# Straight-line VectorE code for the state-space layers, and ScalarE's share in combining the experts

### Which function is being tuned?

```python
x = x + 0.5 * ffn(layernorm(x))
x = x + attn(layernorm(x))          # two state-space layers and a final norm
x = x + 0.5 * ffn(layernorm(x))

# ffn, its end: each token's two expert rows are weighted and added
y_flat = ye[flat_e, minimum(pos, C - 1)] * valid[:, None]
y = (y_flat.reshape(T, K, D) * w[..., None]).sum(axis=1)

# one state-space layer, its core: 256 channels with 16 states each
dA = exp(dt[..., None] * A)
dBu = (dt * xc)[..., None] * Bm[:, :, None, :]
h = dA_t * h + dBu_t                # for each of the 512 steps
y = einsum('ben,bn->be', h, C_t)
```

### What does the change do?

VectorE's program for the layers is written out for all 32 units instead of looping; the other engines keep their loops. In combining, ScalarE multiplies the second expert's rows by their weights in place, and signals `scaled`; VectorE weights and adds the first expert's rows tile by tile as before, then waits for `scaled` and adds the whole second half in one instruction of 1024 elements in a partition. ScalarE's part of the combination is written out too, and it applies the norm of a group after it has scaled the next one.

```diff
-                            for k in range(2):
-                                for t in range(GT):
-                                    tile = bass.ds(g * GT + t, 1)
-                                    src = X[:, tile, :] if k == 0 else xo[:, par, t:t + 1, :]
-                                    ins = nc.vector.scalar_tensor_tensor(
-                                        xo[:, par, t:t + 1, :], yk[:, par, k, t:t + 1, :],
-                                        gate_wt[:, tile, k], src, ALU.mult, ALU.add)
-                                ch.step(ins)
-                                ch.wait()
+                            for t in range(GT):
+                                tile = bass.ds(g * GT + t, 1)
+                                ins = nc.vector.scalar_tensor_tensor(
+                                    xo[:, par, t:t + 1, :], yk[:, par, 0, t:t + 1, :],
+                                    gate_wt[:, tile, 0], X[:, tile, :], ALU.mult, ALU.add)
+                            ch.step(ins)
+                            ch.wait()
+                            dve.wait_ge(scaled, g + 1)
+                            ch.step(nc.vector.tensor_tensor(xo[:, par], xo[:, par], yk[:, par, 1], ALU.add))
+                            ch.wait()
...
+                    def scale_second(g, par):
+
+                        act.wait_ge(y_loaded[par], 32 * (g // 2) + 32)
+                        for t in range(GT):
+                            k = g * GT + t
+                            ins = nc.scalar.activation(yk[:, par, 1, t, :], yk[:, par, 1, t, :], ACT.Identity,
+                                                       scale=gate_wt[:, k, 1:2])
+                        ins.then_inc(scaled, 1)
+
+                    def layer_norm(g, par):
+                        act.wait_ge(group_scalars, 8 + 4 * g + 4)
+                        act.wait_ge(ln_stored[par], 16 * (g // 2) + 16)
+                        for t in range(GT):
+                            ins = nc.scalar.activation(xln[:, par, t, :], xo[:, par, t, :], ACT.Identity,
+                                                       bias=gnmr[:, par, t:t + 1],
+                                                       scale=grstd[:, par, t:t + 1])
+                        ins.then_inc(ln_ready, 1)
+                        act.wait_ge(ln_ready, 2 + g + 1)
+                        act.dma_start(ln_v[g], xln[:, par]).then_inc(ln_stored[par], 16)
...
+                    for g in range(NG):
+                        scale_second(g, g % 2)
+                        if ln_dst is not None and g >= 1:
+                            layer_norm(g - 1, (g - 1) % 2)
+                    if ln_dst is not None:
+                        layer_norm(NG - 1, (NG - 1) % 2)
...
                 start(pieces)
-                units(dve.Fori, body)
+                for u in range(NU):
+                    body(u, u % 2, u // NSEQ)
                 gate(NU - 1, 1)
```

More of the change, by code:

```diff
@@ L791, in emit_moe @@
         summed = sem("summed")
+        scaled = sem("scaled")
         out_stored = [sem("out_stored0"), sem("out_stored1")]
@@ L883, in _ @@
                                 ch.wait()
-                    @block.scalar
-                    def _(act):
+                @block.scalar
+                def _(act):
+                    def scale_second(g, par):
[16 more added lines that the diff above has]
+                    if ln_dst is not None:
                         act.sem_inc(ln_ready, 2)
```

### What did one profiled run look like?

The page is one execution under the profiler, slowest core; times in us unless marked ns, Lnnn a source line. Parts: engine busy times, 40 slices in busy tenths (PEclk is TensorE's granted clock), DMA queues, the critical chain, the costliest instruction groups (busy, mean ns, idle before and its releaser), DMA issues. The chain is left out here.

```text
span 2984.2 us, 42447 instructions
## 1 busy us (share of the span) xinstructions
PE 2134.4 (72%) x11440; PEld 1512.6 (51%) x11440; DVE 2158.0 (72%) x3886; ACT 1583.2 (53%) x2423; POOL 2292.2 (77%) x1431
## 2 busy tenths in 40 slices
PE   2319999138888888888888878888788422199990
PEld 2206777115555555555555555555555422177770
DVE  6622222529999999999999999999999788312214
ACT  2313333247677776777777677676776244133330
POOL 3764666419999999999999999999999637646661
PEclk9999999668999999999999998999989755599995
DMA  8524444536665556665566655565555422034445
GB/s 310 192 75 115 111 110 106 163 114 172 179 174 175 177 172 181 177 176 178 170 183 176 180 165 169 176 175 173 171 168 178 129 96 88 26 101 110 108 98 175
DMA packets 330645, 452.90 MB, mean 152 GB/s; under 512 B 47585, under 2 KB 171154, under 8 KB 328289
## 3 DMA queue, kind: packets, MB, share of 16 engines
q1 hardware_dynamic: 297120, 420.75, 48.4%
q0 software_dynamic: 30720, 24.63, 3.1%
q10 hardware_dynamic: 2688, 6.29, 0.6%
HBM read 375.18 MB, written 88.83 MB: 155 GB/s over the span
## 5 line engine op out<-in xcount | busy, mean ns | idle before, releaser
L1501 POOL TENSOR_TENSOR Hst<-Hst,Cb 128x1024 f32<-128x1024 f32 x512 | 1197.7, 2365 | 29.5 <-DVE Hst L1430 23.6
L1430 DVE TENSOR_TENSOR_SCAN Hst<-dA,DBX 128x512 f32<-128x512 f32 x768 | 892.5, 1205 | 8.8 <-ACT dA L1361 8.8
L1633 PE MATMUL Y_a<-ident,Hst 128*128 128x128 f32 x4096 | 545.9, 288 | 95.8 <-POOL Hst L1501 95.5
L780 POOL DMA_INDIRECT y_rows<-ye,rows_out x320 | 392.6, 1227 | 260.4 <-DVE ye L754 180.1
L1633 PEld LDWEIGHTS Y_a<-ident,Hst 128*128 128x128 f32 x4096 | 486.4, 148 | 197.0 <-POOL Hst L1501 116.9
L1424 DVE TENSOR_TENSOR DBX<-DTX,Bb 128x512 f32<-128x512 f32 x768 | 489.5, 685 | 44.7 <-ACT DTX L1310 32.1
L1361 ACT ACTIVATE dA<-dt,lt 128x511 f32<-128x511 f32 x768 | 488.9, 709 | 12.0 <-ACT dblT L1275 10.8
L725 ACT ACTIVATE hT<-H,b 128x615 f32<-128x615 f32 x256 | 198.1, 774 | 386.4 <-PE H L705 384.3
L568 POOL DMA_INDIRECT xe_slots<-xn,sidx x256 | 256.1, 1000 | 175.6 <-issue 118.6
L1317 ACT ACTIVATE DBX<-dt,lt 128x512 f32<-128x512 f32 x256 | 177.1, 692 | 295.6 <-DVE Hst L1430 295.6
L741 DVE COPY xeT<-XT 128x615 f32<-128x615 f32 x64 | 51.1, 799 | 372.0 <-PE XT L677 372.0
(11 more groups left out here) (150 smaller groups left out, 2696.5 us busy)
## 6 DMA issues: line engine op xcount, KB each, us to landing
Cb<-bc_rows SPq DMA_DIRECT2D x512, 256.0 KB, 3.8
Bb<-bc_rows SPq DMA_DIRECT2D x384, 256.0 KB, 3.4
w<-in_w SPq DMA_DIRECT2D x128, 256.0 KB, 4.0
Bs<-bc_rows SPq DMA_DIRECT2D x128, 256.0 KB, 5.3
xe_slots<-empty SPq DMA_DIRECT2D x10, 1983.4 KB, 18.3
xe<-xe_slots SPq DMA_DIRECT2D x64, 258.0 KB
yk<-y_rows SPq DMA_DIRECT2D x32, 512.0 KB, 5.3
y_rows<-zeros SPq DMA_DIRECT2D x8, 1024.0 KB, 8.6
```

The source lines that it names most:

```text
L780: nc.gpsimd.indirect_dma_start(out=y_rows, in_=ye[0:n, q, s, :], in_offset=None, out_offset=bass.IndirectOffsetOnAxis(ap=rows_out[0:n, q, ...
L1430: v_.tensor_tensor_scan(H[:, n % RH, h, :], dA[:, m % RA, h, :], DBX[:, h, :], 0.0, ALU.mult, ALU.add).then_inc(scanned, 1)
L1501: g_.tensor_tensor(H[:, n % RH], H[:, n % RH], Cb[:, s, :].unsqueeze(1).to_broadcast([P, EH, L]), ALU.mult).then_inc(h_times_c, 1)
L1633: ins = mm(Y[:, t, h * P:(h + 1) * P], H[:, n % RH, h, t * P:(t + 1) * P], ident[:], is_transpose=True, start=False, stop=(n == NST - 1 an ...
```

### What were the times without the change?

| what | before |
|---|---|
| median of 3 runs | 2985.54 us |
| the profiled execution, its span | 2985.98 us, 2984.2 us |
| VectorE busy | 2158.0 us (72%), 3886 instructions |
| GpSimd busy | 2292.2 us (77%) |
| ScalarE busy | 1583.2 us (53%) |
| TensorE busy | 2134.4 us (72%) |
| stretch 1000 to 1300 us (first layer): VectorE, GpSimd, TensorE busy | 298.08, 287.70, 248.98 us |
| stretch 1900 to 2200 us (second layer): VectorE, GpSimd, TensorE busy | 290.92, 280.11, 251.26 us |
| first combination, VectorE from first to last instruction | 557.59 to 616.12 us |
| last combination, first VectorE instruction | 2936.07 us |

### What happened to the run time?

Faster: a run takes 0.85% less time than it did.

The kernel takes 2958.73 us after the change (median of 6 runs, 2957.26 to 2960.89), against 2984.49 us before (6 runs, 2980.55 to 2987.49, the three of the prediction among them). The ratio is 0.9915, with a 95% interval from 0.9903 to 0.9928: 25.8 us faster, where 16 were forecast, and just outside the range on its low side.

What follows compares the result with a forecast made beforehand. VectorE was taken to set the pace in the layers. Gains of 12 us there, 4 and 1 in the two combinations, less 1 for handshakes, gave 2985.5 - 16 = 2969.5 us, between 2961 and 2979.

Steps and rivals of the forecast that it cites:

- 12 for the layers: Layers: straight-line code on VectorE removes the issue gaps at five jumps back, gaining 11 to 12.6 us.
- 4 for the first combination: First combination: a group goes from 7.3 us to about 6.8, 4 us gained in all.
- 1 for the last: Last combination: 3.2 + 1.2 us of scaling and adding after a load replace 2.2 + 2.2, 0 to 2 us gained.
- less 1 for handshakes: Whole change: new handshakes cost 1 us, taken off the summed gain of 17 us.
- the price of the loop: Layers: 12.6 us of VectorE's issue in five pieces of up to 2.9 us, matched to five jumps back.
- ScalarE's price in the last combination: Last combination: ScalarE's scaling needs 0.40 us for a tile, 3.2 us for a group.
- The strongest rival: Layers: fetching straight-line code costs 2.5 us in each of twelve stretches, adding 30 us; about 2998 us, slower's chance 0.05.

### Why was the prediction wrong: right in direction and mechanism, short by 10 us?

The forecast of 16 us was a sum of four terms: 12 for the layers, 4 for the first combination, 1 for the last, less 1 for handshakes. The profiled executions show 15.4, 5.9 and 5.5 us, and no separate cost of handshakes. The largest miss is the last combination, the next the layers.

**The main cause of the gain, in the layers, was named rightly.** VectorE paces the layers, and 12.6 us of its time went into five jumps back of the second layer's loop. With only VectorE's layers written out, and the old combination, the kernel took 2967.6 us against 2984.7, and the stage of the layers fell from 1692.5 to 1677.1 us. That is the larger part of the gain; the two combinations bring the other 11.4 us of the profile, and by the medians 8.8 us.

**Why only the second loop's jumps cost, the prediction left open.** It is where the loop lies in the program. Both loops have 318 instructions, and a block of the fetched program has 128. The first loop touched three blocks and its jumps were free; the second touched four and waited about 2.5 us at each jump, with 30 instruction packets in 600 us against 1 in 520. With only the new combination, whose code is 28 instructions shorter, both loops had moved onto four blocks: ten gaps, 26.6 us, and 2994.3 us, slower than before. With 67 idle increments in front, which put each of them onto three blocks, the same kernel had no gap and took 2963.6 us. 30.7 us hang on the place alone. That the place decides is shown; where exactly the edges lie, and how many blocks are held, is inferred from which loops wait and from the packets.

The Trainium skill, Runtime: NRT & Kernel Launch, section "Instruction fetch mechanics", says that an engine holds 32 KiB of its program in two lines of 16 KiB, refilled in sequence, and that a jump whose target is no longer held stalls for a fetch. This case's traces agree with the stall (2.2 to 3.2 us). They differ on the step of the refill: VectorE's packets here are 8 KB and come singly, one for each 128 instructions, and there the measurement decides. On what is held they show no difference. Two lines of 256 instructions with an edge 193 to 209 past a multiple of 256 would sort the six loops just as well. The five packets in each turn of a waiting loop speak for the smaller step, four blocks touched and one fetched ahead, but no run here separates the two rules.

**First step that failed: the price of the loop was taken from its jumps only (12.6 us at most).** The unit itself is dearer in a loop: 52.51 us against 52.38 written out, for 24 units 3.1 us. The kernel before had both kinds, so this could have been read from it ahead of the run. The difference sits at one place: the gap of a scan that waits for ScalarE's powers is 0.32 us in a loop and 0.19 outside, 30 waits and 8.8 us becoming 5.8. The loop's code has register instructions for its wait values (167 of its 318, where a unit written out has none), which is the likely cause; it was not tried apart from the loop. The five units with a jump are 13.1 us longer together than their neighbours. 13.1 + 3.1 us, less 0.9 us of a longer wait for TensorE at the end of the layers (3.7 before, 4.5 after), gives the 15.4 us to a tenth; the prediction had 12. That last wait is not a cost of straight-line code: it is 3.7 or 4.5 us in kernels of either kind.

**Second step that failed: ScalarE's price in the last combination, and so the gain there (1 us forecast, 5.5 in the profile).** The prediction took 0.40 us a tile from the norm's instruction, which reads a bias and a scale for each partition, so that ScalarE's 3.2 us would replace VectorE's 2.2 and eat the gain. The scaling reads only a scale and takes 0.305 us, 2.44 a group; it also starts 0.3 us before VectorE, so it is done when VectorE's first pass is. With a bias of zeros added, the same instruction took 0.40 us, which shows that the operand makes the difference. With the scaling as it is, a group is summed in 3.5 us and not 4.5, and as each load waits for the group two before it, that shortens every round. How much of the 5.5 us is due to this stays open: the same code took 38.8, 39.5 and 42.1 us in three kernels, with the loads landing at different times, against 44.3 and 45.0 for the old code. Nor was ScalarE's price all that was off: with the bias added, so at the very price the prediction used, a group took 4.2 us and the last combination 42.1, still 2.9 us under the 45.0 before. The prediction counted both engines from one start, 3.2 + 1.2 against 2.2 + 2.2; in the trace ScalarE starts 0.3 us ahead of VectorE.

**The first combination's number came near by luck** (4 us forecast, 5.9 measured). It too was priced with ScalarE at 3.2 us a group. With the scaling made that dear by the added bias it took 57.4 us, only 1.1 us under the old 58.5, so at the assumed price the 4 us would not have come; with the real price it took 52.7.

**The strongest rival, that straight-line code would have to wait for its fetches, did not happen.** The prediction gave it about 2998 us (its own terms, 12.6 and 4 us gained and 30 lost, make 2999). The code is fetched throughout, one packet each 66 us, and no gap of issue is left. A fetch that runs ahead in sequence is free here; only a jump to a block no longer held waits.

**The handshakes** (1 us forecast) can't be told apart: what they cost is inside the two combinations' 5.9 and 5.5 us. Outside the stages that were changed, the profile moved by -0.3 us in sum (-1.2, -0.8 and +1.7), which is within what such stretches differ by between traces.

### What carries over to other kernels?

If one hardware loop has a gap of issue at each jump and a like one has none, look at where they lie in the program: code far away, made longer or shorter, switched 13 to 30 us on or off here, and a change can seem to cost what only its length caused. Price a loop by its units as well as by its jumps, by setting a unit in the loop beside one written out. Price an instruction from a row with the same operands, since a bias for each partition alone made ScalarE's tile a third dearer.

### What did the hardware show that was not expected?

- A loop of 318 instructions jumped back for nothing in one place, and for 2.2 to 3.2 us of issue in another; where it started 12 instructions before a block's edge, a second gap of 0.7 to 1.0 us followed, and the unit with the jump took 3.3 to 4.4 us more.
- VectorE's straight-line code at 1.9 instructions in a microsecond costs one 8 KB packet each 66 us and no time.
- ScalarE on 128x128 fp32 with a scale for each partition took 0.305 us a tile, and with a bias as well 0.40 us. VectorE took 0.27 us a tile for a weighted addition (8 in 2.19 us), 0.21 us for a plain one (8 in 1.70 us), and 0.15 us as part of one addition of 1024 elements (1.23 us).
